# The last layer in one stage, its fp32 activations as three 16-bit parts, and the result stored tile by tile

## The diff under test

All of the last layer becomes one stage, in which each engine has a program of its own. The weights are written to SBUF in bf16. Each fp32 activation is kept as three parts: the upper 16 bits of its word, read in place as every second 16-bit word; the upper 16 bits of the rest (the word minus that part, in fp32), read in the same way; and what is then left, written as bf16. ScalarE evicts all chunks, VectorE makes the rests and GpSimd the last parts. Each product becomes three with the same weights, added in the same PSUM bank. All eight banks of PSUM form a ring. Each token tile is stored by a DMA of its own as soon as it is finished, and the stage with the single store is gone.

```diff
--- before.py
+++ after.py
@@ -317,6 +317,11 @@
             if statistics:
                 idle_products(chip, pe, turned[0][0], 4)
 
+        if "pool" in work:
+            @block.gpsimd
+            def _(pool):
+                work["pool"](pool)
+
 
 def matmul_jobs(chip, jobs, loads, setup=None, nbanks=6, then=None, stats=None, twice=False, ahead=(), also=None, first=None):
 
@@ -628,70 +633,156 @@
     return words, [(words[n], w[f"k{n}"]) for n in range(3)]
 
 
+def upper_half(t):
+
+    return t.bitcast(BF16).rearrange("p m (n two) -> p m n two", two=2)[:, :, :, 1]
+
 def binary_mlp(chip, X, xn, xnT, ident, w, front, ahead):
+
 
 
     F = 1024
     FC = F // P
+    CHUNKS = 2 * FC
     with ExitStack() as es:
         sb = buffers(chip, es)
-        W0, W1, W2 = sb(P, DC, F), sb(P, FC, F), sb(P, FC, D)
-        h1, h2 = sb(P, FC, T), sb(P, FC, T)
+        W0, W1, W2 = sb(P, DC, F, dtype=BF16), sb(P, FC, F, dtype=BF16), sb(P, FC, D, dtype=BF16)
+        whole, rest = [sb(P, FC, HALF) for _ in range(3)], [sb(P, FC, HALF) for _ in range(3)]
+        last = [sb(P, FC, HALF, dtype=BF16) for _ in range(3)]
         sc = sb(P, 3)
         k0, k1, k2 = (b.bitcast(U8) for b in front)
-
-        def relu_to(dst, n):
-            def write(eng, acc):
-                if is_scalar_engine(eng):
-                    return eng.activation(dst, acc, ACT.Relu, scale=sc[:, n:n + 1])
-                return eng.tensor_scalar(dst, acc, sc[:, n:n + 1], 0.0, ALU.mult, ALU.max)
-            return write
-
-        def first_bits(dve):
-            dve.tensor_tensor(W0[:, :, :], k0[:, 0:2, :], k0[:, 2:4, :], ALU.subtract)
-
-        def more_bits(dve, chain):
-            chip.wait_far(dve)
-            chain.link(dve.tensor_scalar(sc[:, 0:1], sc[:, 0:1], 4.0, None, ALU.mult))
-            chain.link(dve.tensor_scalar(sc[:, 1:2], sc[:, 1:2], 2.0, None, ALU.mult))
-
-
-        def bits_of_scalar(to, bits):
-            def work(act, done):
-                act.activation(to, bits, ACT.Copy, scale=2.0, bias=-1.0)
-            return work
-
-        def bits_of_vector(to, bits):
-            def work(dve, done):
-                dve.tensor_scalar(to, bits, 2.0, -1.0, ALU.mult, ALU.add)
-            return work
-
-        by_scalar = {2 * k: bits_of_scalar(W1[:, k, :], k1[:, k, :]) for k in range(4)}
-        for n in range(2):
-            by_scalar[8 + 2 * n] = bits_of_scalar(W2[:, 4 * n:4 * n + 4, :], k2[:, 4 * n:4 * n + 4, :])
-        by_vector = {2 * k + 1: bits_of_vector(W1[:, 4 + k, :], k1[:, 4 + k, :]) for k in range(4)}
-
-        jobs = []
-        for h in range(2):
-            for m in range(FC):
-                jobs.append((h, [(W0[:, k, tile(m)], xnT[:, k, halves(h)]) for k in range(DC)], (P, HALF),
-                             ("act", "dve")[m % 2], relu_to(h1[:, m, halves(h)], 0)))
-        normed_jobs(chip, X, xn, xnT, ident, jobs,
+        x_rest = whole[2][:, 0:2 * DC, :].rearrange("p (k h) t -> p k (h t)", k=DC)
+        x_last = last[2][:, 0:2 * DC, :].rearrange("p (k h) t -> p k (h t)", k=DC)
+        x_parts = (upper_half(xnT[:, :, :]), upper_half(x_rest), x_last)
+        parts = [(upper_half(whole[n][:, :, :]), upper_half(rest[n][:, :, :]), last[n][:, :, :]) for n in range(3)]
+
+        def home(c):
+            return (0, 1, 2, 0)[c // FC], c % FC
+
+        def mlp(st, turned, banks, dve_copied, act_copied, act_steps, statistics):
+            (first_bits, scaled, x_rested, x_lasted, filled, evicted, rested, lasted, bits_by_act, bits_by_dve, finished,
+             stored) = st.sems(12)
+            ring = banks + [turned[c][h] for c in range(DC) for h in range(2)]
+            work["bits"] = first_bits
+
+            def chunk_bank(c):
+                return ring[c % 8]
+
+            def on_pe(pe):
+                pe.wait_ge(first_bits, 1)
+                for g in range(4):
+                    h = g // 2
+                    if g % 2 == 0:
+                        pe.wait_ge(dve_copied, h + 1)
+                        pe.wait_ge(act_copied, h + 1)
+                    if g == 1:
+                        pe.wait_ge(dve_copied, 2)
+                        pe.wait_ge(act_copied, 2)
+                    for n, x in enumerate(x_parts):
+                        if n and g % 2 == 0:
+                            pe.wait_ge((x_rested, x_lasted)[n - 1], h + 1)
+                        for c in range(4 * g, 4 * g + 4):
+                            if n == 0 and c >= 8:
+                                pe.wait_ge(evicted, c - 7)
+                            for k in range(DC):
+                                ins = pe.matmul(chunk_bank(c)[:, :], W0[:, k, tile(c % FC)], x[:, k, halves(h)],
+                                                start=(n == 0 and k == 0), stop=(n == 2 and k == DC - 1))
+                            if n == 2:
+                                ins.then_inc(filled, 1)
+                for c in range(CHUNKS, 2 * CHUNKS):
+                    h = c // FC - 2
+                    pe.wait_ge(evicted, c - 7)
+                    for k in range(FC):
+                        if c == CHUNKS:
+                            pe.wait_ge((bits_by_act, bits_by_dve)[k % 2], k // 2 + 1)
+                        if c % FC == 0:
+                            pe.wait_ge(lasted, h * FC + k + 1)
+                        for n, x in enumerate(parts[h]):
+                            ins = pe.matmul(chunk_bank(c)[:, :], W1[:, k, tile(c % FC)], x[:, k, :],
+                                            start=(k == 0 and n == 0), stop=(k == FC - 1 and n == 2))
+                    ins.then_inc(filled, 1)
+                pe.wait_ge(bits_by_act, FC // 2 + 2)
+                for j in range(NT):
+                    h = j // 4
+                    pe.wait_ge(evicted, 2 * CHUNKS - 7 + j)
+                    for k in range(FC):
+                        c = CHUNKS + h * FC + k
+                        if j % 4 == 0:
+                            pe.wait_ge(lasted, c + 1)
+                        for n, x in enumerate(parts[home(c)[0]]):
+                            ins = pe.matmul(chunk_bank(j)[:, 0:D], x[:, k, tile(j % 4)], W2[:, k, :],
+                                            start=(k == 0 and n == 0), stop=(k == FC - 1 and n == 2))
+                    ins.then_inc(filled, 1)
+
+            def on_dve(dve):
+                chip.wait_far(dve)
+                c = Chain(dve, scaled)
+                c.link(dve.tensor_scalar(sc[:, 0:1], sc[:, 0:1], 4.0, None, ALU.mult))
+                c.link(dve.tensor_scalar(sc[:, 1:2], sc[:, 1:2], 2.0, None, ALU.mult))
+                for h in range(2):
+                    dve.wait_ge(act_copied, h + 1)
+                    dve.wait_ge(dve_copied, h + 1)
+                    dve.tensor_tensor(x_rest[:, :, halves(h)], xnT[:, :, halves(h)], x_parts[0][:, :, halves(h)], ALU.subtract
+                                      ).then_inc(x_rested, 1)
+                    dve.wait_ge(x_rested, h + 1)
+                    dve.tensor_tensor(x_last[:, :, halves(h)], x_rest[:, :, halves(h)], x_parts[1][:, :, halves(h)],
+                                      ALU.subtract).then_inc(x_lasted, 1)
+                for c in range(2 * CHUNKS):
+                    n, m = home(c)
+                    dve.wait_ge(evicted, c + 1)
+                    dve.tensor_tensor(rest[n][:, m, :], whole[n][:, m, :], parts[n][0][:, m, :], ALU.subtract
+                                      ).then_inc(rested, 1)
+                    if c % 2 and c < FC:
+                        dve.tensor_scalar(W1[:, c, :], k1[:, c, :], 2.0, -1.0, ALU.mult, ALU.add).then_inc(bits_by_dve, 1)
+                for j in range(NT):
+                    dve.wait_ge(filled, 2 * CHUNKS + j + 1)
+                    dve.scalar_tensor_tensor(out=X[:, j, :], in0=chunk_bank(j)[:, 0:D], scalar=sc[:, 2:3], in1=X[:, j, :],
+                                             op0=ALU.mult, op1=ALU.add).then_inc(finished, 1)
+
+            def on_act(act, done):
+                act.wait_ge(scaled, 2)
+                for c in range(2 * CHUNKS):
+                    n, m = home(c)
+                    act.wait_ge(filled, c + 1)
+                    act.activation(whole[n][:, m, :], chunk_bank(c)[:, :], ACT.Relu, scale=sc[:, c // CHUNKS:c // CHUNKS + 1]
+                                   ).then_inc(evicted, 1)
+                    if c % 2 and c < FC:
+                        act.activation(W1[:, c - 1, :], k1[:, c - 1, :], ACT.Copy, scale=2.0, bias=-1.0
+                                       ).then_inc(bits_by_act, 1)
+                    if c in (CHUNKS, CHUNKS + 1):
+                        k = (c - CHUNKS) * 4
+                        act.activation(W2[:, k:k + 4, :], k2[:, k:k + 4, :], ACT.Copy, scale=2.0, bias=-1.0
+                                       ).then_inc(bits_by_act, 1)
+
+            def on_pool(pool):
+                for c in range(2 * CHUNKS):
+                    n, m = home(c)
+                    pool.wait_ge(rested, c + 1)
```

(41 more changed lines are left out.)

## The computation

```python
def _conn_dense(kernel_bool, x):
    w = jnp.where(kernel_bool, jnp.float32(1.0), jnp.float32(-1.0))
    return x @ w

def _L3_ffn_ref(x, k0, k1, k2, s0, s1, s2):     # k0: 512 x 1024, k1: 1024 x 1024, k2: 1024 x 256
    h = jnp.concatenate([x, -x], axis=-1)
    h = s0 * _conn_dense(k0, h)
    h = jax.nn.relu(h) * 2
    h = s1 * _conn_dense(k1, h)
    h = jax.nn.relu(h) * 2
    return s2 * _conn_dense(k2, h)

x = x + _L3_ffn_ref(_layernorm(x, axis=-1), k0, k1, k2, s0, s1, s2)
```

## Where the time went without the edit

| | |
|---|---|
| median of 3 runs | 2870.54 us (2868.66 to 2872.08) |
| span of the profiled execution | 2877.6 us |
| TensorE busy (PE) | 2685.8 us, 93% |
| VectorE (DVE), ScalarE (ACT), GpSimd (POOL) busy | 50%, 34%, 11% |
| first product of the last layer | at 2702.54 us |
| TensorE in the last layer's third stage | from 2844.43 us, 27.86 us |

### One profiled run, no edit

How to read it: one execution, slowest core, us unless ns; L and a number is a source line. 1 busy time by engine, 2 the same in 40 slices (tenths; PEclk the granted TensorE clock), 3 DMA queues, 4 the chain that set the end, 5 groups by cost and what they waited for, 6 DMA issues and landing times. The chain is left out here.

```text
span 2877.6 us, 46131 instructions
## 1 busy us (share of the span) xinstructions
PE 2685.8 (93%) x17958; PEld 1897.3 (66%) x17958; DVE 1427.6 (50%) x2465; ACT 991.9 (34%) x2211; POOL 305.0 (11%) x367
## 2 busy tenths in 40 slices
PE   8889979999998989799999988889999999899899
PEld 4667965666666569556666668846666663677545
DVE  4573235777777430255444452254454443799500
ACT  2352225666665213232222211232222223677200
POOL 2002021000000010100000002110000000478100
PEclk9999989999999989899999998999999999999999
DMA  9345853111111029512111024531111110122000
GB/s 301 100 133 177 299 198 80 45 31 45 31 31 45 4 70 325 172 65 67 45 66 67 34 98 172 193 107 47 64 67 45 66 50 1 59 88 81 33 1 15
DMA packets 96790, 259.97 MB, mean 90 GB/s; under 512 B 18916, under 2 KB 44232, under 8 KB 89048
## 3 DMA queue, kind: packets, MB, share of 16 engines
q1 hardware_dynamic: 85512, 240.17, 25.1%
q0 software_dynamic: 3840, 10.49, 1.1%
q10 hardware_dynamic: 7248, 6.65, 0.7%
HBM read 236.13 MB, written 21.14 MB: 89 GB/s over the span
## 5 line engine op out<-in xcount | busy, mean ns | idle before, releaser
L2206 DVE TENSOR_REDUCE buf<-acc 128x1 f32<-128x1024 f32 x128 | 150.7, 1219 | 346.4 <-PE acc L2098 346.4
L2175 ACT ACTIVATE buf<-acc,buf 128x1024 f32<-128x1024 f32 x128 | 142.7, 1115 | 343.9 <-DVE buf L2206 343.9
L2092 PE MATMUL acc<-buf 128*128 128x512 f32 x512 | 235.1, 602 | 6.0 <-ACT buf L2175 3.4
L359 PE MATMUL acc<-buf 128*128 128x256 f32 (+4 forms) x768 | 227.2, 490 | 10.4 <-PEq L89 10.4
L2120 PE MATMUL acc<-buf 128*128 128x256 f32 x1024 | 231.7, 379 | 1.5 <-ACT buf L2185 1.5
L2120 PEld LDWEIGHTS acc<-buf 128*128 128x128 f32 x1024 | 190.7, 190 | 25.7 <-issue 1.9
L359 PEld LDWEIGHTS acc<-buf 128*128 128x128 f32 (+2 forms) x768 | 133.5, 192 | 106.1 <-issue 97.9
L2222 DVE COPY buf<-acc 128x1024 f32<-128x1024 f32 x128 | 156.1, 1219 | 91.6 <-PE acc L2107 91.6
L2570 ACT ACTIVATE buf<-acc,buf 128x512 f32<-128x512 f32 x256 | 172.6, 686 | 75.0 <-DVE buf L2604 75.0
L2604 DVE TENSOR_REDUCE buf<-acc 128x1 f32<-128x512 f32 x256 | 158.9, 683 | 63.5 <-PE acc L2482 63.5
L2494 PEld LDWEIGHTS acc<-identity,buf 128*128 128x128 f32 x1024 | 114.3, 141 | 84.0 <-issue 78.2
(11 more groups left out here) (401 smaller groups left out, 4482.3 us busy)
## 6 DMA issues: line engine op xcount, KB each, us to landing
buf<-in_L_ffn_W SPq DMA_DIRECT2D x52, 1024.0 KB, 6.9
buf<-in_ctx SPq DMA_DIRECT2D x48, 768.0 KB, 4.3
buf<-in_ctxT SPq DMA_DIRECT2D x64, 512.0 KB, 5.4
buf<-in_L_ffn_w SPq DMA_DIRECT2D x36, 704.0 KB
buf<-state_rows SPq DMA_DIRECT2D x32, 512.0 KB
buf<-in_ctxT SPq DMA_DIRECT2D x96, 128.0 KB, 5.5
buf<-in_L_ffn_w SPq DMA_DIRECT2D x18, 640.0 KB
buf<-in_ctxT SPq DMA_DIRECT2D x32, 256.0 KB, 4.7
```

Of the source, the lines that this page charges most:

```text
L359: ins = pe.matmul(banks[n % nbanks][rows(r), 0:w], lhsT, rhs, start=(k == 0), stop=(k == len(pairs) - 1))
L2092: pe.matmul(acc_s[y][:, halves(h)], q0[:, b, 2 * r:2 * r + 2, :], ct0[x][:, halves(h)], start=True, stop=False)
L2175: act.activation(probs[u % 4][:, :], acc_s[u % 2][:, :], ACT.Exp, bias=negmax[:, u % 4:u % 4 + 1], accum_out=total[:, u % 4:u % 4 + 1]).th ...
L2206: dve.tensor_reduce(negmax[:, u % 4:u % 4 + 1], acc_s[u % 2][:, :], AX.X, ALU.max, negate=True).then_inc(max_ready, 1)
```

## Measured

Faster: a run takes 1.6% less time than it did.

| | before | after |
|---|---|---|
| median (lowest to highest), 4 runs each | 2869.82 us (2868.66 to 2872.08) | 2826.02 us (2822.34 to 2828.12) |
| ratio, 95% interval | | 0.9842 (0.9825 to 0.986) |
| span of the profiled execution | 2877.6 us | 2826.3 us |

The change takes 43.8 us off, 1.6%. The spans differ by 51.3 us, but 7.6 us of that lie ahead of the last layer. To leave them out, I measure the layer from the start of its normalising (line 230 on VectorE, at 2697.02 before and at 2689.41 after) to the end of the span: 180.6 us before, 136.9 us after, 43.7 us less. That is the same as the difference of the medians.

What follows compares the result with a forecast made beforehand. The prediction took TensorE to bound the last layer. Products 41 us, borders 2.4 us and the end 2.4 us, less 1 us of net waiting, gave 45 us off and a forecast of 2826 us, between 2818 and 2842 us.

Steps and rivals of the forecast that it cites:

- A 16-bit product costs a quarter of an fp32 one: Last layer's products on TensorE: 0.215 us per 512 columns, three cost three quarters; gain 7 + 27 + 7 = 41 us.
- Reading every second word might halve TensorE's rate: Two of the three parts: products at 1.25 times the fp32 time, some 40 us more, near 2906 us; slower: 0.05.
- The splitting keeps up: Per 128x512 chunk: ScalarE 0.69, VectorE about 0.65, GpSimd about 1.2 us, against TensorE's 1.3 (first part) or 5.2 us (middle).
- Two microseconds of waiting for the split of the layer's input: Start of the last layer: two VectorE subtractions of 1.3 us behind the copies, about 2 us of waiting.
- The end and the borders: Last layer: two stage borders go, 2 x 1.2 us; a 128 KB last store saves 2 us, its border 0.4 us.
- an earlier start: Start of the last layer: 1 us gained, set against about 2 us of waiting for the input's split.
- The sum of 45 us: Whole last layer: total gain, 41 + 2.4 + 2.4 - 1 = 45 us.

## Afterwards

### Why the prediction was right

The last layer was and is bound by TensorE, and the change makes its products cheaper: three 16-bit products in place of each fp32 one. That is the main cause. With the same one-stage form (one stage, eight banks of PSUM, a store for each tile) but fp32 products the kernel took 2863.5 us, with the 16-bit ones 2826.0 us: 36 to 38 of the 43.8 us, by the medians and by the length of the layer.

- *A 16-bit product costs a quarter of an fp32 one.* The forecast's weakest term, since no row showed a 16-bit product. It holds: an fp32 product of 512 columns took 0.858 us, a 16-bit one 0.2158 us where its columns lie side by side; with 256 columns 0.432 and 0.109 us. The middle part gained 26.0 us where 28.2 us with its border were forecast. The term was a little too large because two of the three parts are read as every second 16-bit word: such a product takes 0.2254 us. With all operands of the second and third part dense, the middle part fell from 85.33 to 82.88 us.
- *Reading every second word might halve TensorE's rate* was the strongest way to a slower kernel. It costs 4.5% more time for a product in the moving operand and nothing in the stationary one (20.97 and 20.98 us for the third part).
- *The splitting keeps up.* It does: TensorE was not idle at all in the second and third part. The costs per chunk were larger than forecast, since VectorE and GpSimd slow each other in the first part: 1.06 us instead of 0.65, and 1.45 us instead of 1.2. With both subtractions on VectorE they took 0.69 us each and the time was the same. The room ends before a factor of two: with GpSimd's work doubled TensorE stalled for 3.0 us in the first chunk of the second part, and the kernel took 2833.7 us.
- *Two microseconds of waiting for the split of the layer's input* was too much. With five products on zeros put into TensorE's wait ahead of it, the first part ran at full clock. It took 21.8 us from its first product to the second part's, and its 96 products at the prices above make 21.3 us (64 x 0.2254 + 32 x 0.2158): 0.5 us of waiting. In the profile of the change the first part took 23.1 us, 1.3 us more, at a lower clock of TensorE. The kernel before also ran the start of the layer at the lower clock, which cost it 1.7 us, so the clock leaves 0.4 us in favour of the change.
- *The end and the borders.* The stores one by one were forecast at 2.4 us with the border; 2.4 us by the two profiles, and putting the single store back cost 3.4 us. All that belongs to the form, without the products, is the step from 2871.4 to 2863.5 us in the fp32 version, of which some 1.7 us are the clock at the start of the layer: 6.2 us without them, where 5.8 us were forecast (1 us from an earlier start, two borders of 1.2 us, 2.4 us at the end).

The sum of 45 us met 43.7 us in the last layer, and its terms erred in both directions. At full clock the products gave 37.6 us and not 41 us: 24.5 us in the second part, 6.7 us in the third, and 6.4 us in the first without its waiting. Of the 3.4 us that are missing, 3.1 us are the strided reads (2.45 us in the second part, 0.6 us in the first). The wait for the split took 0.5 us and not 2 us, the form gave 6.2 us and not 5.8 us, and the clock gave 0.4 us that were not forecast. So the mechanism and the range were right, but the median of 2826.02 us beside the forecast of 2826 us is luck: these errors partly cancel, and the forecast started from a time before of 2870.54 us, where 2869.82 us was measured.

The experiments also give a faster version. With two parts per activation (16 of the 24 bits of significand), both dense and made straight from the sums in PSUM, the kernel took 2779.2 us, 0.9686 of the time before. It leaves out the third part, so it is not the exact product that the change computes.

### What to carry to other kernels

If one factor of an fp32 product is exact in 16 bits, three 16-bit products can take its place. In this kernel they cost 75% of it with dense operands and 78% in the second part as it stands (3 x 0.2158 and 3 x 0.2222 beside 0.858 us), and two dense ones cost half. That is a gain only where the engines that split keep up, which is read from their time per chunk beside TensorE's. Where a part is the moving operand, put it densely into SBUF if the writing engine has the time: 0.2158 us a product here instead of 0.2254. Measure one stage from a fixed instruction of its own to the end: here the start of the layer moved by up to 16 us between executions, while its length, at the same clock, came out the same within 0.1 us.

### What was not expected of the hardware

- A moving operand that takes every second 16-bit word costs 0.2254 us per 512 columns instead of 0.2158; as stationary operand it cost nothing more (20.97 and 20.98 us for 192 products of 256 columns).
- VectorE's conversion of 1024 weights took 0.69 us with GpSimd idle and 1.53 us beside it, and no wait stands before it (0.0 us idle): the longer instruction is the only sign.
- A stall of TensorE of 3.0 us in two pieces was followed by 4.6 us at half clock, and cost 6.2 us in all, in the one execution that shows it. Behind the same wait of 2.17 us at the start of the layer the clock was down in five of nine executions. What decides it is open.
